# Block scores on quarters of TensorE's array, and transposes by DMA in half of the groups

**Trace summary.** The page is one execution under the profiler, slowest core; times in us unless marked ns, Lnnn a source line. Parts: engine busy times, 40 slices in busy tenths (PEclk is TensorE's granted clock), DMA queues, the critical chain, the costliest instruction groups (busy, mean ns, idle before and its releaser), DMA issues.

```text
span 1642.0 us, 24085 instructions; the slowest of 8 cores (1619.3 to 1642.0 us)
## 1 busy us (share of the span) xinstructions
PE 1573.6 (96%) x8448; PEld 724.7 (44%) x8448; DVE 838.5 (51%) x1314; ACT 422.2 (26%) x609; POOL 217.2 (13%) x317
## 2 busy tenths in 40 slices
PE   4869999999799999999999999999999999999997
PEld 1434444444344444444444444444444444444443
DVE  1662566526555267543664446643665536644433
ACT  1412342023330233202440134302342024411110
POOL 2040113211202001022001210022000220002001
PEclk9867899999999999999999999999999999999999
DMA  9782799339933375414451243513444144312411
GB/s 156 140 139 42 145 172 190 109 81 212 231 87 122 89 211 162 116 52 143 141 156 64 89 143 129 154 52 104 143 137 119 52 141 141 129 65 83 150 63 52
DMA packets 57124, 201.35 MB, mean 123 GB/s; under 512 B 6192, under 2 KB 10288, under 8 KB 55984
## 3 DMA queue, kind: packets, MB, share of 16 engines
q0 software_dynamic: 25472, 85.99, 26.2%
q1 hardware_dynamic: 31536, 113.83, 20.7%
HBM read 218.67 MB, written 33.55 MB: 154 GB/s over the span
## 4 chain that ended last, share of the span: by engine, by line
PE 90%; DMA 6%; issue 1%; DVE 1%; ACT 1%; POOL 0%; POOLq 0%; SPq 0%; DVEq 0%; ACTq 0%
PE ps_f L529 39%; PE ps_f L545 20%; PE ps_a L433 12%; PE ps_a L413 7%; PE ps_a L487 7%; DMA ring<-wqk 3%; PE ps_t L463 2%; DMA wv_s<-wv 2%; DMA wqk_s<-ring 1%; PE ps_t L473 1%; PE ps_s L450 1%; PE ps_s L502 1%; DMA ring<-wgu_s 1%; DVE pm L760 0%; ACT pT L649 0%
## 5 line engine op out<-in xcount | busy, mean ns | idle before, releaser
L529 PE MATMUL ps_f<-x1T,ring 128*128 128x512 bf16 x3072 | 702.1, 384 | 12.3 <-DMA ring<-wgu_s 6.1
L529 PEld LDWEIGHTS ps_f<-x1T,ring 128*128 128x128 bf16 x3072 | 298.7, 99 | 368.9 <-issue 43.7
L545 PE MATMUL ps_f<-wd_s,hT 128*128 128x512 bf16 x1536 | 336.2, 379 | 1.0 <-DVE hT L780 1.0
L770 DVE SCALAR_TENSOR_TENSOR th<-th,ps_f 128x512 f32<-128x512 f32 x192 | 132.0, 687 | 394.3 <-ACT th L675 392.3
L545 PEld LDWEIGHTS ps_f<-wd_s,hT 128*128 128x128 bf16 x1536 | 149.4, 98 | 177.5 <-issue 1.5
L675 ACT ACTIVATE th<-ps_f 128x512 f32<-128x512 f32 x192 | 114.7, 597 | 307.3 <-PE ps_f L529 307.3
L433 PE MATMUL ps_a<-xT_s,ring 128*128 128x512 bf16 x768 | 173.9, 379 | 0.5 <-DMA ring<-wqk 0.4
L780 DVE TENSOR_TENSOR hT<-th,ps_f 128x512 bf16<-128x512 f32 x192 | 131.9, 687 | 61.5 <-PE ps_f L529 58.2
L827 DVE SCALAR_TENSOR_TENSOR x<-ps_f,x 128x512 f32<-128x512 f32 x64 | 44.2, 691 | 190.2 <-PE ps_f L545 190.2
L664 ACT ACTIVATE x1T<-ps_s 128x1024 bf16<-128x1024 bf16 x32 | 32.5, 1024 | 361.4 <-PE ps_s L502 361.2
L413 PE MATMUL ps_a<-wv_s,xT_s 128*128 128x512 bf16 x512 | 120.6, 393 | 4.6 <-DMA wv_s<-wv 4.6
(11 more groups left out here) (44 smaller groups left out, 811.0 us busy)
## 6 DMA issues: line engine op xcount, KB each, us to landing
ring<-wgu_s SPq DMA_DIRECT2D x144, 512.0 KB, 3.9
ring<-wgu POOLq DMA_DIRECT2D x48, 512.0 KB, 8.5
ring<-wqk_s SPq DMA_DIRECT2D x40, 512.0 KB, 3.6
x<-x POOLq DMA_DIRECT2D x32, 512.0 KB, 7.2
y<-x POOLq DMA_DIRECT2D x32, 512.0 KB, 3.1
wgu_s<-ring SPq DMA_DIRECT2D x24, 512.0 KB, 8.8
xT_s<-xT POOLq DMA_DIRECT2D x8, 1024.0 KB, 11.0
wd_s<-wd POOLq DMA_DIRECT2D x12, 512.0 KB, 11.0
```

The source lines that it names most:

```text
L529: i = tn.matmul(ps_f[:, b:b + 512], w[:, wi * 1024 + k * 128:wi * 1024 + (k + 1) * 128], x1T[:, k * 512:(k + 1) * 512], start=(k == 0), st ...
L545: i = tn.matmul(ps_f[:, b:b + 512], hT[:, m * 512 + l * 128:m * 512 + (l + 1) * 128], wd[:, m * E + half * 512:m * E + (half + 1) * 512], ...
L770: v.scalar_tensor_tensor(t, t, 1.0, ps_f[:, b:b + 512], ALU.add, ALU.mult).then_inc(v_st, 1)
```

**Timings so far.**

- time, median of 3 runs: 1631.35 us
- the profiled execution's own time: 1643.69 us
- its span on the slowest core: 1642.0 us
- TensorE matmuls busy: 1573.6 us (96%)
- VectorE busy: 838.5 us (51%)
- ScalarE busy: 422.2 us (26%)
- TensorE in the chain that ended last: 90%
- DMA in that chain: 6%

**Computes.**

```python
qkv = x @ W_qkv.T + b_qkv
q, k, v = jnp.split(qkv, 3, axis=-1)
q = q * 64 ** (-0.5)
# to_blocks: (b, t, 1024) -> (b, 16 heads, t // 64, 64, 64)
qb, kb, vb = (to_blocks(q), to_blocks(k), to_blocks(v))
attn = softmax(einsum('bhnld,bhnmd->bhnlm', qb, kb), axis=-1)
out = einsum('bhnlm,bhnmd->bhnld', attn, vb)     # back to (b, t, 1024)
x = layernorm(x + out @ W_out.T + b_out)
gate = einsum('bsd,hd->bsh', x, w_gate / 127)    # hidden 3072
up = einsum('bsd,hd->bsh', x, w_up / 127)
x = layernorm(x + einsum('bsh,dh->bsd', silu(gate) * up, w_down / 127))
```

**Change tried.** The scores of a unit were eight matmuls that gave 128x128 each, of which the two diagonal blocks of 64x64 were used; they become sixteen matmuls of 64x64, one block of a pair on either half of the output partitions, and the softmax takes the maximum and the subtraction over 128 partitions at once. For groups 4 to 7 (`TDMA = 4`) the transposes of the probabilities and of the normalised rows leave TensorE and ScalarE and become transposing DMAs on SyncE's queue. The queries and keys of group 1 are computed in the prologue, into the place of rows of x that are loaded later, with x of group 1 in a buffer of its own and their weights where the hidden activations come later. The slots of the units move one step earlier. The order of the first loads on GpSimd's queue changes, the storing of kept tiles is issued three tiles later, and the q and k weights are stored one group later. The diff, cut to its core:

```diff
@@ -27,18 +27,19 @@
 FSCALE = 0.5 * S127 * S127 * S127
 QSCALE = 0.125
 LNEPS = 1e-5
+TDMA = 4
 def qk_slot(c):
+    return 2 * c + 2
+
+
+def s_slot(c):
     return 2 * c + 3
-def s_slot(c):
+def soft_slot(c):
     return 2 * c + 4
-
-
-def soft_slot(c):
-    return 2 * c + 5
 def t_slot(c):
@@ -72,7 +73,7 @@
 def keep_at(kind, c):
     if kind == "qk":
-        return 2
+        return 3
     if c >= 16:
         return 0
     return 1 if c % 2 else 2
@@ -207,7 +221,42 @@
         def qk_first(c):
-            return wd[:, c * 2048:(c + 1) * 2048]
+
+            if c < 6:
+                return hT[:, c * 2048:(c + 1) * 2048]
+            return wd[:, (c + 4) * 2048:(c + 5) * 2048]
+
+        def qk_of(a, c):
+
+            if a == 1 and c < 6:
+                return x1[:, 4 * E:7 * E].bitcast(BF16)[:, c * 1024:(c + 1) * 1024]
+            o = ((NU * a + c) % 3) * 1024
+            return qk[:, o:o + 1024]
+
+        def wait_pT(e, n):
+
+            if n < NU * TDMA:
+                e.wait_ge(a_t, n + 1)
+            else:
+                e.wait_ge(d_pt[n % 2], 16 * ((n - NU * TDMA) // 2 + 1))
...
@@ -238,19 +287,52 @@
         def _(sq):
             for dst, src in ((ident, ident_in), (bqkvT, bqkvT_in), (boutb, bout_in)):
                 sq.dma_start(out=dst[:], in_=src).then_inc(d_const, 16)
-            for tile in TILES:
+            def transpose_x1(a):
+                if a > 0:
+                    sq.wait_ge(p_u, MCH * a)
+                for l in range(4):
+                    g = 4 * a + l
+                    sq.wait_ge(v_nb, g + 1)
+                    sq.dma_start(out=x1T[:].rearrange("p (k j) -> p k j", j=512)[:, :, l * 128:(l + 1) * 128],
+                                 in_=x1b[:, (g % 2) * E:(g % 2 + 1) * E], transpose=True).then_inc(d_xt[g % 2], 16)
+
+            def transpose_p(a, c):
+                n = NU * a + c
+                o = (n % 2) * 1024
+                if n >= 2:
+                    sq.wait_ge(p_o, n - 1)
+                sq.wait_ge(v_p, 2 * n + 2)
+                sq.dma_start(out=pT[:, o:o + 1024].rearrange("p (q m) -> p q m", m=128),
+                             in_=pm[:, o:o + 1024], transpose=True).then_inc(d_pt[n % 2], 16)
+
+            def keep(tile):
+                kept = wqk_s if tile[0] == "qk" else wgu_s
+                sq.wait_ge(d_cast[slot(tile)], LANDED[tile])
+                sq.dma_start(out=kept[tile[2]], in_=ring_of(tile)).then_inc(d_keep[slot(tile)], 16)
+
+            def load(tile):
                 kind, s, c = tile
-                kept = wqk_s if kind == "qk" else wgu_s
                 at = keep_at(kind, c)
-                if is_kept(tile):
-                    sq.wait_ge(d_cast[slot(tile)], LANDED[tile])
-                    sq.dma_start(out=kept[c], in_=ring_of(tile)).then_inc(d_keep[slot(tile)], 16)
-                elif not is_cast(tile):
-                    if s == at + 1:
-                        first = (kind, at, c)
-                        sq.wait_ge(d_keep[slot(first)], KEPT[first])
-                    wait_slot_free(sq, tile)
-                    sq.dma_start(out=ring_of(tile), in_=kept[c]).then_inc(d_load[slot(tile)], 16)
+                if s == at + 1:
+                    first = (kind, at, c)
+                    sq.wait_ge(d_keep[slot(first)], KEPT[first])
+                wait_slot_free(sq, tile)
+                sq.dma_start(out=ring_of(tile),
+                             in_=(wqk_s if kind == "qk" else wgu_s)[c]).then_inc(d_load[slot(tile)], 16)
+
+            for i, tile in enumerate(TILES):
+
+                before = TILES[i - RING] if i >= RING else None
+                step = before if before and before[0] == "gu" else None
+                if step and step[2] == 0 and step[1] >= TDMA:
+                    transpose_x1(step[1])
+                if i >= 3 and is_kept(TILES[i - 3]):
+                    keep(TILES[i - 3])
+                if not is_cast(tile):
+                    load(tile)
+                c = unit_at(soft_slot, step[2]) if step else None
+                if c is not None and TDMA <= step[1] + 1 < NS:
+                    transpose_p(step[1] + 1, c)
             for l in range(4):
                 sq.wait_ge(d_y[l], 16 * NS)
@@ -320,31 +404,28 @@
             load_qk(1)
             load_halves(wv, wv_in, 0, d_wv)
             load_halves(wv, wv_in, 1, d_wv)
+            load_xT(1)
             for c in range(2, NU):
                 load_qk(c)
             for l in range(4):
                 load_x(l)
             load_halves(wo, wo_in, 0, d_wo)
             load_halves(wo, wo_in, 1, d_wo)
-            load_xT(1)
-            load_cast(("gu", 0, 0))
-            load_cast(("gu", 0, 1))
+            for j in range(RING):
+                load_cast(("gu", 0, j))
+            for q in range(5):
+                load_wd(q)
             g.wait_ge(d_const, 16 * 3)
             for l in range(4):
                 add_bias(l)
-            for j in range(2, RING):
-                load_cast(("gu", 0, j))
-            for q in range(NU, MCH // 2):
+            for q in range(5, MCH // 2):
                 load_wd(q)
             for l in range(4):
                 rstd1(l)
             for j in range(RING, MCH):
                 load_cast(("gu", 0, j))
-                if j >= 9 and j % 2 == 1:
-                    load_wd((j - 9) // 2)
-                if j == 12:
-                    for l in range(3):
-                        load_x(4 + l)
+            for l in range(3):
+                load_x(4 + l)
             for s in range(NS):
                 a = s + 1
@@ -398,81 +479,88 @@
...
             def queries_keys(a, c):
-                n = NU * a + c
                 if a > 1:
                     tile = ("qk", a, c)
                     wait_tile(tn, tile)
                     w = ring_of(tile)
                 else:
                     if a == 0:
+                        if c == 0:
+                            tn.wait_ge(d_xT0, 16)
+                        tn.wait_ge(d_qk[c], 16)
+                    elif c == 0:
                         tn.wait_ge(d_xT, 16)
-                        tn.wait_ge(d_qk[c], 16)
                     w = qk_first(c)
...
             def scores(a, c):
                 n = NU * a + c
-                o = (n % 3) * 1024
-                if c > 0:
-                    tn.wait_ge(v_sub, 2 * n)
-                elif a > 0:
+                w = qk_of(a, c)
+                if n > 0:
+                    tn.wait_ge(v_sub, n)
+                if c == 0 and 0 < a <= TDMA:
                     tn.wait_ge(a_xt, 4 * a)
-                tn.wait_ge(a_q, n + 1)
-                tn.wait_ge(a_k, n + 1)
+                tn.wait_ge(a_q, QK_NO[a, c])
+                tn.wait_ge(a_k, QK_NO[a, c])
                 for l in range(4):
-                    for r in range(2):
-                        i = tn.matmul(ps_s[:, r * 512 + l * 128:r * 512 + (l + 1) * 128],
-                                      qk[r * 64:r * 64 + 64, o + l * 128:o + (l + 1) * 128],
-                                      qk[r * 64:r * 64 + 64, o + 512 + l * 128:o + 512 + (l + 1) * 128],
-                                      start=True, stop=True)
+                    for b in range(2):
+                        o = l * 128 + b * 64
+                        for r in range(2):
+                            i = tn.matmul(ps_s[b * 64:b * 64 + 64, r * 512 + l * 64:r * 512 + (l + 1) * 64],
+                                          w[r * 64:r * 64 + 64, o:o + 64],
+                                          w[r * 64:r * 64 + 64, 512 + o:512 + o + 64],
+                                          start=True, stop=True)
                 i.then_inc(p_s, 1)
             def transposes(a, c):
                 n = NU * a + c
+                o = (n % 2) * 1024
                 if n > 0:
                     tn.wait_ge(a_o, n)
                 tn.wait_ge(v_p, 2 * n + 2)
                 for q in range(8):
-                    o = (n % 2) * 1024 + q * 128
                     i = tn.transpose(ps_t[:].bitcast(BF16)[:, q * 128:(q + 1) * 128],
-                                     pm[:, o:o + 128], ident[:])
+                                     pm[:, o + q * 128:o + (q + 1) * 128], ident[:])
                 i.then_inc(p_t, 1)
             def attend(a, c):
                 n = NU * a + c
-                tn.wait_ge(a_t, n + 1)
+                o = (n % 2) * 1024
+                if n > 0:
+                    tn.wait_ge(a_o, n)
+                wait_pT(tn, n)
                 for l in range(4):
                     for r in range(2):
                         h = 2 * c + r
                         i = tn.matmul(ps_t[r * 64:r * 64 + 64, l * 128:(l + 1) * 128],
                                       vt[:, l * E + h * 64:l * E + (h + 1) * 64],
-                                      pT[:, (r * 4 + l) * 128:(r * 4 + l + 1) * 128],
+                                      pT[:, o + (r * 4 + l) * 128:o + (r * 4 + l + 1) * 128],
```

(138 more changed lines are left out.)

**Forecast.** TensorE was taken to bound the kernel, except in the prologue. Idle time filled 13, clock 10 and transposes 24, less 8 for new waits, gave 39 us: 1592 us expected, between 1562 and 1640.

**Outcome.** The kernel now needs 4.3% less time.

| | before | after |
|---|---|---|
| time, median of the runs compared (three before, two after) | 1630.6 us | 1560.5 us |
| ratio, 95% interval | | 0.957 (0.9542 to 0.9598) |
| profiled execution's own time | 1643.69 us | 1561.66 us |
| span of its slowest core | 1642.0 us (core 5) | 1560.1 us (core 0) |
| mean granted clock over the span, lowest and highest core of that execution | 0.971 to 0.989 | 0.993 to 0.997 |

The change made the kernel 70 us faster, 39 us were forecast, and the time lies 1.5 us under the range.

The account below looks back on a forecast made before the run.

Parts of the forecast that it names:

- Direction: Whole kernel: faster, expected 1592 us; chances 0.57 for faster by over 2%, 0.23 within 2%, 0.20 slower.
- The bound: Feed-forward stages: TensorE is busy for all 180.00 us between 950 and 1130 us, so only work taken from it counts.
- Transposes: Groups 4 to 7: transposes taken from TensorE give 29.6 us, counted as 24 because modelled ends overlap their neighbours.
- Queries and keys: Group 1's 29.0 us of matmuls move from first feed-forward stage to prologue, where about 13 us fill idle time.
- 10 us for the clock: Prologue, 80 to 120 and 150 to 200 us: fuller TensorE work holds the clock longer, gaining 10 us.
- the chain of softmax: Prologue, 80 to 120 us: said to hold TensorE, busy for 26.91 of 40 us at a clock of 0.68.
- I count nothing for them: Scores, 3.2 us per group: twice as many matmuls of half the columns, counted as no gain.
- off the path: Softmax on VectorE: it loses half of its maximum and subtraction work, claimed not to affect the critical path.
- I allow 8 us: Transposing transfers share one queue with the 512 KB loads: 8 us of loss allowed for new waits.
- The strongest case against the change: Transposing transfers hold the transfer engines 9 us, weight loads come late: 96 us lost against 47 gained, 1680 us.

**Why the prediction was right in direction and too small.**

**The cause of the outcome.** The kernel became 70 us faster (1630.6 to 1560.5 us) because TensorE, which is busy for 96% of the span, lost work and idle time in four places: on core 7, near full clock in both profiles, 38 us of busy and 25 us of idle time. Undone one at a time, each showed its worth: queries and keys of group 1 back in the first feed-forward stage, with the old order of the first loads and of the prologue's units, 1584.6 us (24 us longer); all transposes on TensorE, 1582.6 us (22); stores of kept tiles at once, 1569.6 us (9); scores of 128x128 with the long softmax, 1569.1 us (9). That is 64 of 70 us, if the four add up. The last 6 were not isolated. Some 4 of them are in the six later stages with attention: undisturbed steps of such a stage took 138.4 us before, and 137.8 in the changed kernel with the old scores and softmax. The slots of the units, which lie one step earlier and reorder these steps, may be the reason; no run undid them. Up to 3 are in the third stage, which took 140.3 us before and 137.2 to 140.4 after on seven cores; on the slowest core it took 144.1.

**Direction: right. The bound: right for the undisturbed stages only.** The forecast read one window, 950 to 1130 us, and said that only work taken from TensorE counts in the feed-forward stages. The stages of the last four groups became 4.8 us shorter in their steps and 1.8 to 3.6 us in their down products, on all cores alike. The second stage went from 143.7 to 151.2 us down to 137.1 to 138.7, and there most of the gain is a wait that went away.

**Transposes: right.** 24 us were counted and 22 measured by putting them back.

**Queries and keys: the sum was right by luck, its parts were not.** The forecast let 13 of 29 us fill idle time and added 10 us for the clock, 23 together; the measured worth is 24. But the matmuls cost the prologue about 11 us, not 16: with them left out altogether the kernel took 1549 us. And putting them back with the old order of loads lengthened stage 0 by 35 us or more, not 29, because the bias additions of the next group then fell beside softmax multiplications in its last steps: VectorE held TensorE for 4.9 us, and the clock was 0.90 over the last 34 us of the steps. The 0.81 of the clock between 150 and 200 us, from which most of the 10 us came, was a matter of the core that was read: another core of the same execution was at 1.00 there, and had its loss of clock between 90 and 110 us, at 0.53.

**The idle time of the prologue was not only the chain of softmax.** Core 0 of the kernel before, DVE and POOL in the timeline from 84 us on, and TensorE's next transposes:

```profile
84.34 10.67 DVE L760 TENSOR_TENSOR pm<-eb,ercp 64x512 bf16<-64x512 bf16 x2 [0.17 <-DVE ercp L754]
...
85.22 9.23 POOL L281 TENSOR_TENSOR x<-x,boutb 128x1024 f32<-128x1024 f32 x4
...
95.16 1.01 PE L463 MATMUL ps_t<-ident_s,pm 128*128 128x128 bf16 x8 [9.46 <-DVE pm L760]
```

The probabilities of the last unit but one waited for four bias additions of GpSimd, TensorE stood for 9.46 us behind them, and its clock was 0.53 between 90 and 110 us, near the lower level of 1.2 GHz. In the kernel after, the additions no longer stand behind a load that waits for the last keys, and run amid full TensorE work, here on core 5:

```profile
60.40 9.71 POOL L365 TENSOR_TENSOR x<-x,boutb 128x1024 f32<-128x1024 f32 x4 [42.48 <-DMA x<-x]
...
66.51 4.15 DVE L866 TENSOR_TENSOR pm<-eb,ercp 64x512 bf16<-64x512 bf16 x2 [0.17 <-DVE ercp L860]
```

The Trainium skill ("SBUF — State Buffer", section "SBUF: two separate sides") says that VectorE and GpSimd share a pair of ports as an exclusive lock, and that a VectorE operation with two SBUF inputs is blocked for as long as a GpSimd instruction that reads SBUF holds it. The traces agree: 10.67 us for two operations that take 0.69 us each, and they end 0.6 us after the additions. Here one multiplication alone took 9.95 us, beside four additions in a row.

That the early additions alone shorten the prologue is not shown. It took 132.4 to 134.9 us with the queries and keys of group 1 left out and the additions early, and 132.5 to 135.3 with the queries and keys put back in the first stage and the additions late (six and four cores of one execution each); the order of the units differed too.

**The scores: the step "I count nothing for them" failed, and with it "off the path" for VectorE's maximum and subtraction.** They are worth 9 us together. The 64 matmuls of a group took 3.2 us and the 128 smaller ones 2.5, which gives the 0.6 to 0.7 us that a later stage lost when both were put back. The rest lies in the prologue, 3 to 6 us, and the first stage, 1.9 us. There VectorE's two maximum and two subtraction operations of 0.69 us, which became one of each, are the likely reason, for the forecast itself had the prologue held by the chain of softmax; matmuls and softmax were not put back apart. The Trainium skill ("TensorEngine Tiling (Array Packing)", "Theoretical Speedup") promises up to 2x for a dimension of 64 or less. Here 3.2 to 2.5 is 1.3x.

**New waits: the step "I allow 8 us" failed.** The strongest case against the change rested on a transposing transfer of 9 us. It takes 3.1 us to land. The loads beside it do suffer a little, those of q and k weights landing after 4.2 to 4.5 us against 3.2 to 3.9 with all transposes on TensorE, but TensorE had no wait for a DMA between 690 and 1425 us, the stages with transposing DMAs, on any core.

**The stall of the second stage was left out of the sum.** Its steps took 143.7 to 151.2 us before, against 138.4 us in an undisturbed stage; one wait of 6.15 us for a reload stood in the trace, and the diff moved the stores that the reload queued behind. With each store issued at its own place again and not three tiles later, the third stage, in which the q and k weights are now stored, grew to 143.6 to 147.5 us and the kernel by 9 us. A rest is left: in the kernel after, the slowest core still took 144.1 us in that stage, with 4.9 us of waits for casting loads. The three errors together, 9 for scores, 8 for waits and 9 for the stall, make 26 of the 31 us by which the forecast fell short.

**What to carry to other kernels.**

Price every edit of a diff, also those that look like housekeeping: here issuing the stores three places later in an in-order queue was worth as much as the whole change of scores and softmax. Before reading a clock off one core, compare the cores of the run; the slowest core of one profile had losses that the median run does not have. When idle time of the busiest engine is to be filled, ask first what makes it: part of it may be another engine's instruction that can run earlier. Then test that step alone, since another wait may take its place.

**What the runs showed of the hardware that was not expected.**

Two short VectorE multiplications (0.69 us each alone) with both inputs in SBUF lasted 10.67 us beside 9.23 us of GpSimd additions, and 8.23 us in the same situation with the old order of loads. With the moved queries and keys left out, in one execution two cores ran at 0.80 to 0.82 between 40 and 90 us and at 0.81 between 145 and 205 us, and took 1562.2 and 1564.7 us, while the other six took 1541.0 to 1547.2 us with the same program; with the prologue filled, TensorE had a clock of 1.00 from 40 to 205 us on seven cores and 0.98 on the eighth. The filling does not rule such a pair out: in one execution with scores of 128x128 and the prologue filled, two cores took 1584.4 and 1587.1 us at a mean clock of 0.976 and 0.977. And 48 transposing DMAs raised the packets under 512 B from 6192 to 56880, while the loads of gate and up weights landed at most 0.7 us later by median and those of q and k weights 0.4 to 1.2 us later, each core against itself with all transposes on TensorE.
